# Rotary attention of a two-layer perceiver: from token-by-feature to feature-by-token projections

## The diff under test

q, k and two more copies of them, with the halves of the features swapped (by weight rows in another order), are projected straight from `XNT`, features on the partitions and 512 tokens in a row. The rotary sum `q*cos + swapped q*sin` is made there, q's on VectorE and k's on ScalarE (bias) and GpSimd, so nothing is transposed for the scores. The softmax of a block subtracts its maximum on VectorE and takes one exponential over 128x128. v is weighed by 16 products a block, on the 32 partitions of each sequence, into PSUM banks that held the projections. v's bias is added behind that, on the heads. The output projections, additions and statistics follow after all blocks' scores. Buffers are doubled or cover all blocks.

```diff
-        xs = sb("xs", [P, TB * P])
...
-        pbd = sb("pbd", [P, TB, BT, S])
...
+        qc, qs, kp, kc, ks = (sb(n, [P, NB]) for n in ("qc", "qs", "kp", "kc", "ks"))
...
+        qr, kr = ([sb(f"{n}{k}", [P, NB]) for k in range(2)] for n in ("qr", "kr"))
...
+        qk_ps = ps("qk_ps", [P, 4, NB])
+        sc_ps = ps("sc_ps", [P, 2, NB])
+        vo_ps = ps("vo_ps", [P, 2, NB])
...
             def project(i):
...
+                for m, (read, n) in enumerate((("q_turned", 2 * i - 1), ("q_turned", 2 * i), ("k_copied", 2 * i - 1), ("k_copied", 2 * i))):
+                    wait(pe, s[read], n)
+                    nc.tensor.matmul(qk_ps[:, m, :], w[:, m * D:(m + 1) * D], XNT[:, i * NB:(i + 1) * NB],
+                                     start=True, stop=True).then_inc(s["qk_mm"], 1)
+                wait(pe, s["v_copied"], i)
                 for t in range(TB):
...
+                    last = nc.tensor.matmul(vo_ps[:, 0, t * P:(t + 1) * P], XNT[:, i * NB + t * P:i * NB + (t + 1) * P],
+                                            w[:, 4 * D:5 * D], start=True, stop=True)
+                last.then_inc(s["v_mm"], 1)
...
             def score(i):
...
+                pe.wait_ge(s["q_roped"], i + 1)
+                pe.wait_ge(s["k_roped"], i + 1)
+                wait(pe, s["shifted"], i - 1)
...
+            def weigh(i):
+                pe.wait_ge(s["pT_ready"], i + 1)
+                pe.wait_ge(s["v_copied"], i + 1)
+                pe.wait_ge(s["k_copied"], 2 * NBLK)
+                if i == NBLK - 1:
+                    pe.wait_ge(s["o_copied"], NBLK - 1)
+                for t in range(TB * i, TB * i + TB):
+                    for b in range(BT):
                         r = slice(S * b, S * b + S)
...
+                        last = nc.tensor.matmul(qk_ps[:, b, S * t:S * t + S], v[r, t, :], prT[r, t, :],
                                                 start=True, stop=True)
...
             project(0)
...
             for i in range(NBLK):
+                if i + 1 < NBLK:
+                    project(i + 1)
                 score(i)
+            for i in range(NBLK - 1):
                 weigh(i)
...
+            for i in range(NBLK - 1):
                 output(i)
...
+            weigh(NBLK - 1)
+            output(NBLK - 1)
...
+            def keys(i):
+
+                for m, a in ((2, kp), (3, kps)):
+                    act.wait_ge(s["qk_mm"], 4 * i + m + 1)
+                    wait(act, s["k_turned"], 2 * i + m - 3)
+                    nc.scalar.activation(a[:, :], qk_ps[:, m, :], ACT.Identity, bias=bT[:, m:m + 1]).then_inc(s["k_copied"], 1)
...
+            def exponential(i):
+                act.wait_ge(s["shifted"], i + 1)
+                nc.scalar.activation(pr[:, mine(i), :], sm[:, mine(i), :], ACT.Exp, scale=D ** -0.5).then_inc(s["exp_done"], 1)
...
+            def rope_keys(i):
+                pool.wait_ge(s["k_copied"], 2 * i + 1)
+                wait(pool, s["k_roped"], i)
+                nc.gpsimd.tensor_tensor(seq(kc[:, :]), seq(kp[:, :]), angle("cosT"), ALU.mult).then_inc(s["k_turned"], 1)
+                pool.wait_ge(s["k_copied"], 2 * i + 2)
+                nc.gpsimd.tensor_tensor(seq(ks[:, :]), seq(kps[:, :]), angle("sinT"), ALU.mult).then_inc(s["k_turned"], 1)
+                pool.wait_ge(s["k_turned"], 2 * i + 2)
+                wait(pool, s["scored"], i - 1)
+                nc.gpsimd.tensor_tensor(kr[i % 2][:, :], kc[:, :], ks[:, :], ALU.add).then_inc(s["k_roped"], 1)
+
+            def add_bias(i):
+                nc.gpsimd.tensor_tensor(X[:, mine(i), :], X[:, mine(i), :], bo[:, :].unsqueeze(1).broadcast_to([P, TB, D]),
+                                        ALU.add).then_inc(s["xb_ready"], 1)
+
             for i in range(NBLK):
...
+                rope_keys(i)
+                add_bias(i)
...
+            def rope_queries(i):
+                dve.wait_ge(s["qk_mm"], 4 * i + 1)
+                wait(dve, s["q_roped"], i)
+                nc.vector.scalar_tensor_tensor(seq(qc[:, :]), seq(qk_ps[:, 0, :]), bT[:, 0:1], angle("cosT"),
+                                               ALU.add, ALU.mult).then_inc(s["q_turned"], 1)
+                dve.wait_ge(s["qk_mm"], 4 * i + 2)
+                nc.vector.scalar_tensor_tensor(seq(qs[:, :]), seq(qk_ps[:, 1, :]), bT[:, 1:2], angle("sinT"),
+                                               ALU.add, ALU.mult).then_inc(s["q_turned"], 1)
+                dve.wait_ge(s["q_turned"], 2 * i + 2)
+                wait(dve, s["scored"], i - 1)
+                nc.vector.tensor_tensor(qr[i % 2][:, :], qc[:, :], qs[:, :], ALU.add).then_inc(s["q_roped"], 1)
...
+            rope_queries(0)
             for i in range(NBLK):
...
+                if i + 1 < NBLK:
+                    rope_queries(i + 1)
+                shift(i)
                 probabilities(i)
...
+            for i in range(NBLK):
                 update(i)
```

More of the change, by code:

```diff
@@ L1359, in rope_attention @@
     sem = lambda n: cx.enter_context(nc.semaphore(f"{name}_{n}"))
-    names = ("xb_ready", "xs_ready", "qkv_mm", "qk_ready", "v_ready", "cos_done", "swap_done", "roped",
-             "qkT_mm", "qkT_copied", "scored", "max_ready", "bias_ready", "exp_done", "rsum_ready", "probs_ready",
-             "pT_ready", "spread", "o_mm", "o_copied", "out_mm", "x_updated")
+    names = ("xb_ready", "qk_mm", "v_mm", "q_turned", "q_roped", "k_copied", "k_turned", "k_roped", "v_copied",
+             "scored", "max_ready", "shifted", "exp_done", "sum_ready", "rsum_ready", "probs_ready",
+             "pT_ready", "o_mm", "o_copied", "out_mm", "x_updated")
     s = {n: sem(n) for n in names}
@@ L1365, in rope_attention @@
     NBLK = T // TB
-    HALF = D // 2
+    NB = TB * P
     with ExitStack() as mem:
@@ L1369, in rope_attention @@
         ps = lambda n, sh: mem.enter_context(nc.psum_tensor(f"{name}_{n}", sh, F32))
-        wqkv, wo, bqkv, bo = (W[n] for n in ("wqkv", "wo", "bqkv", "bo"))
-        xs = sb("xs", [P, TB * P])
[L1372 to L1377, removed]
-        pbd = sb("pbd", [P, TB, BT, S])
-        table = sb("table", [P, 1])
[L1380 to L1384, removed]
+        w, wo, bT, bo = (W[n] for n in ("wqkv", "wo", "bT", "bo"))
+        qc, qs, kp, kc, ks = (sb(n, [P, NB]) for n in ("qc", "qs", "kp", "kc", "ks"))
+        kps = sb("kps", [P, NB])
+        qr, kr = ([sb(f"{n}{k}", [P, NB]) for k in range(2)] for n in ("qr", "kr"))
+        v = sb("v", [P, T, D])
+        nmax, sums, rsum = (sb(n, [P, T]) for n in ("nmax", "sums", "rsum"))
+        sm, pr, prn, prT = (sb(n, [P, T, S]) for n in ("sm", "pr", "prn", "prT"))
+        table = sb("table", [P, 1])
+        oT = sb("oT", [P, T, BT, S])
+        qk_ps = ps("qk_ps", [P, 4, NB])
+        sc_ps = ps("sc_ps", [P, 2, NB])
+        vo_ps = ps("vo_ps", [P, 2, NB])
         block = mem.enter_context(nc.Block())
+        seq = lambda a: a.rearrange("p (n s) -> p n s", s=S)
+        angle = lambda n: con[n].unsqueeze(1).broadcast_to([P, NB // S, S])
+        mine = lambda i: slice(i * TB, (i + 1) * TB)
+        each = lambda a, i: a[:, mine(i)].unsqueeze(2).broadcast_to([P, TB, S])
         @block.tensor
@@ L1393, in project @@
             def project(i):
-                pe.wait_ge(s["xs_ready"], i + 1)
-                wait(pe, s["v_ready"], i)
-                for t in range(TB):
[L1397 to L1408, removed]
+                for m, (read, n) in enumerate((("q_turned", 2 * i - 1), ("q_turned", 2 * i), ("k_copied", 2 * i - 1), ("k_copied", 2 * i))):
+                    wait(pe, s[read], n)
+                    nc.tensor.matmul(qk_ps[:, m, :], w[:, m * D:(m + 1) * D], XNT[:, i * NB:(i + 1) * NB],
+                                     start=True, stop=True).then_inc(s["qk_mm"], 1)
@@ L1410, in score @@
+                wait(pe, s["v_copied"], i)
+                for t in range(TB):
+                    last = nc.tensor.matmul(vo_ps[:, 0, t * P:(t + 1) * P], XNT[:, i * NB + t * P:i * NB + (t + 1) * P],
+                                            w[:, 4 * D:5 * D], start=True, stop=True)
+                last.then_inc(s["v_mm"], 1)
             def score(i):
-                pe.wait_ge(s["qkT_copied"], i + 1)
-                wait(pe, s["exp_done"], TB * i)
+                pe.wait_ge(s["q_roped"], i + 1)
@@ L1413, in score @@
+                pe.wait_ge(s["k_roped"], i + 1)
+                wait(pe, s["shifted"], i - 1)
                 for t in range(TB):
                     for b in range(BT):
-                        r = slice(S * b, S * b + S)
-                        last = nc.tensor.matmul(sc_ps[r, S * t:S * t + S], qkT[:, 2 * t, r], qkT[:, 2 * t + 1, r],
-                                                start=True, stop=True)
+                        at = t * P + S * b
+                        last = nc.tensor.matmul(sc_ps[S * b:S * b + S, i % 2, S * t:S * t + S], qr[i % 2][:, at:at + S],
+                                                kr[i % 2][:, at:at + S], start=True, stop=True)
@@ L1426, in weigh @@
```

(129 more changed lines are left out.)

## The program it belongs to

```python
qkv = x @ w_qkv.T + b_qkv            # x: layer norm of the stream, (64, 32, 128)
Q, K, V = jnp.split(qkv, 3, axis=-1)
# _rope: [x1*cos - x2*sin, x1*sin + x2*cos], x1 and x2 the halves of the 128 features
Q, K = (_rope(Q), _rope(K))
...
logits = jnp.einsum('bqd,bkd->bqk', Q, K) * scale + attn_bias
attn = jax.nn.softmax(logits, axis=-1)
attn_out = jnp.einsum('bqk,bkd->bqd', attn, V)
return attn_out @ w_o.T + b_o
```

## Where the time went without the edit

| | us |
|---|---|
| median of 3 runs (lowest to highest) | 1192.41 (1190.66 to 1194.68) |
| span of the profiled execution | 1197.8 |
| PE busy | 973.7 (81%) |
| DVE busy | 850.5 (71%) |
| ACT busy | 635.5 (53%) |
| POOL busy | 651.2 (54%) |
| the rotary attention, from its first projection to the last statistics | 958.6 to 1032.5 |

### Profiler output for the unedited kernel

The page is one execution under the profiler, slowest core; times in us unless marked ns, Lnnn a source line. Parts: engine busy times, 40 slices in busy tenths (PEclk is TensorE's granted clock), DMA queues, the critical chain, the costliest instruction groups (busy, mean ns, idle before and its releaser), DMA issues. The chain is left out here.

```text
span 1197.8 us, 38794 instructions
## 1 busy us (share of the span) xinstructions
PE 973.7 (81%) x13804; PEld 830.2 (69%) x13805; DVE 850.5 (71%) x1875; ACT 635.5 (53%) x2008; POOL 651.2 (54%) x702
## 2 busy tenths in 40 slices
PE   3799999987799999969698589999999744529983
PEld 2677778776688888855498378877887533519872
DVE  6678787777788888865364768878888756375544
ACT  2788888986323322314241378888888521304330
POOL 4888888884211111112474388888888223017773
PEclk9899999999899999987799699999999767559997
DMA  7110111100300000001012511110110000101124
GB/s 231 37 37 21 35 35 35 35 18 3 158 1 1 0 0 0 0 1 36 13 50 70 213 38 39 36 35 25 28 35 19 3 1 0 36 7 47 50 48 131
DMA packets 24375, 48.15 MB, mean 40 GB/s; under 512 B 4656, under 2 KB 16432, under 8 KB 23664
## 3 DMA queue, kind: packets, MB, share of 16 engines
q1 hardware_dynamic: 20336, 39.08, 11.0%
q0 software_dynamic: 3968, 8.13, 2.7%
HBM read 39.99 MB, written 7.21 MB: 39 GB/s over the span
## 5 line engine op out<-in xcount | busy, mean ns | idle before, releaser
L428 ACT ACTIVATE x_probs<-x_sc,x_nmax 128x257 f32<-128x257 f32 x512 | 236.0, 474 | 66.4 <-DVE x_nmax L495 63.8
L572 PE MATMUL x_sc<-x_kt,x_qbd 128*128 128x257 f32 x1024 | 252.1, 390 | 4.1 <-ACT x_probs L428 2.6
L503 DVE STREAM_TRANSPOSE x_probsT<-x_probs 128x512 f32<-128x512 f32 x256 | 179.5, 701 | 83.1 <-ACT x_probs L428 80.0
L572 PEld LDWEIGHTS x_sc<-x_kt,x_qbd 128*128 128x128 f32 x1024 | 179.1, 191 | 38.9 <-ACT x_probs L428 13.9
L495 DVE TENSOR_REDUCE x_nmax<-x_sc 128x2 f32<-128x514 f32 x256 | 164.7, 673 | 22.0 <-PE x_sc L572 21.2
L307 POOL TENSOR_TENSOR x_qbd<-x_qt,consts 128x512 f32<-128x512 f32 x128 | 136.1, 1063 | 43.5 <-DVE x_qt L449 11.4
L408 ACT COPY cross_vb<-x_vs 32x512 f32<-32x512 f32 x192 | 117.3, 611 | 3.2
L591 PE MATMUL x_oacc<-x_probsT,cross_vb 128*32 128x32 f32 x8192 | 98.0, 199 | 11.7 <-DVE x_probsT L503 10.8
L428 ACT ACTIVATION_READ_ACCUMULATOR x_probs<-x_sc,x_nmax 128x1 f32 x512 | 103.8, 203 | 0.0
L558 PE MATMUL x_pj<-cross_ctx_hl,cross_whi 128*128 128x258 f32 x256 | 81.7, 340 | 25.9 <-POOL cross_ctx_hl L204 23.9
L1190 POOL DMA_INDIRECT f_rows<-inbox,source x62 | 62.9, 1014 | 70.2 <-POOLq L926 48.4
(11 more groups left out here) (219 smaller groups left out, 2059.5 us busy)
## 6 DMA issues: line engine op xcount, KB each, us to landing
cross_ctx_raw<-in_ctx SPq DMA_DIRECT2D x64, 258.0 KB, 3.8
w<-in_f_w SPq DMA_DIRECT2D x1, 3456.0 KB, 13.0
w<-in_f_w SPq DMA_DIRECT2D x1, 3072.0 KB, 10.1
inbox<-rows SPq DMA_DIRECT2D x2, 1024.0 KB, 5.1
rows<-f_outbox SPq DMA_DIRECT2D x8, 256.0 KB, 4.3
w<-in_f_w SPq DMA_DIRECT2D x1, 1728.0 KB, 18.7
a_wqkv<-in_a_wqkv SPq DMA_DIRECT2D x1, 1536.0 KB, 8.9
w<-in_f_w SPq DMA_DIRECT2D x1, 1536.0 KB, 13.3
```

The source lines that it names most:

```text
L428: nc.scalar.activation(probs[q][:, j, :], sc[j // 2][:, j % 2, 0:KV], ACT.Exp, bias=nmax[q][:, j:j + 1], accum_out=sums[q][:, j:j + 1]).th ...
L503: nc.vector.transpose(probsT[q][:, 2 * h:2 * h + 2, :], probs[q][:, 2 * h:2 * h + 2, 0:256]).then_inc(s["p_transposed"], 1)
L572: last = nc.tensor.matmul(sc[j // 2][:, j % 2, 0:KV], qbd[p][:, b, G * j:G * (j + 1), :], KT[p][:, b, 0:KV], start=True, stop=True)
```

## Measured

The edit saved 2.4% of the run time.

The changed kernel takes 1168.49 us (median; 1164.3 to 1169.15) against 1193.55 us before: ratio 0.9761, interval 0.9722 to 0.98, so 24 to 33 us less. The two medians alone differ by 25.1 us (quotient 0.979). The profiled execution's span is 1166.4 us.

What follows compares the result with a forecast made beforehand. The attention stage was taken as bound by a ring of waits, with no engine full. Four blocks at about 6.5 us plus a tail of some 14 us gave 40 us instead of 74, so 1159 us, range 1149 to 1169.

Steps and rivals of the forecast that it cites:

- ring of waits: Rotary attention stage before the change: waits through all engines, once per block, said to bound it at 15 to 16 us a lap.
- The ring is taken apart, and a block costs about 6.5 us: Attention loop: projections run ahead of the softmax, no block's end holds back the next; four blocks at about 6.5 us.
- The term for GpSimd: GpSimd's work in each attention block: four passes of 1.05 us.
- VectorE and GpSimd exclude each other: Attention loop: if the two engines shut each other out throughout, a block costs about 8 us, the stage 46 us.
- The tail takes some 14 us: End of the attention stage: like the last block's 11.9 us with three more output blocks, some 14 us.
- One softmax per block: Softmax in each attention block: four small exponentials go, leaving some 2 us of softmax on VectorE.
- The case for a slower kernel: Attention loop stalls as a ring in four buffers, half clock, about 19 us a block: 1195 us; chance of slower 0.02.

## Review

### Why the prediction was right in direction and too high in gain

**The main cause.** The kernel is faster because the attention stage lost its ring of waits, the chain through all engines that each of the four blocks of sequences had to go round before the next could have its scores. In the profiled executions the stage fell, from layer norm to layer norm, from 81.58 to 50.80 us, and the first lap, from one block's scores to the next block's, from 15.4 to 4.9 us. It took both parts, the layout in which scores need no transposes and no long VectorE passes, and the order that takes every block's scores ahead of any block's ending. With the order alone the stage fell by 11.1 us (kernel 1183.83 against 1195.87 us); with the layout alone and the old order by 0.6 us (1194.84 against 1195.87); with both, and the softmax and weighing (of v by the probabilities) of before, by 33.4 us (1162.04 against 1195.87). The sum of the parts is 11.7 us, so two thirds of the gain belongs to their meeting.

**"The ring is taken apart, and a block costs about 6.5 us."** The ring is gone, and the sum came out: four blocks were forecast at 26 us, and 26.1 us passed from the first projection to the last scores. That the two agree is luck. The laps took 4.9, 5.0 and 5.5 us, and 10.7 us went by before the first scores, with two blocks' projections in them, the first at mostly half clock (5.58 us where 3.7 was forecast). TensorE was forecast to have the most work, near 6 us a block; it was busy for all of 9.90 us of two middle laps, but it ended its projections early and waited 5.04 us for the last block's k. The term for GpSimd was mis-sized: four passes of 1.05 us a block were forecast, and they took 1.26 to 1.74 us each, 5.1 to 5.6 us a block, with almost no gap to the end of the loop (20.20 of 20.52 us busy).

The prediction also gave one reason for the gain where there are two. Removing work was not enough: with the layout alone TensorE waited 7.43 us for the softmax and the spreading and then projected for 6.4 us ahead of scores that could have run. With the projections moved into that wait, the stage was 13.0 us shorter, 11.2 of them from the first scores on. Removing waits was not enough either: with the order alone a ring of 11.3 us was left, bias, the two multiplies of swapped halves (3.45 us) and sum on VectorE, then transposes and projection on TensorE.

**"VectorE and GpSimd exclude each other."** If they did so throughout, the prediction gave a block 8 us and the stage 46 us. The exclusion was seen again (a multiply of 0.29 us took 1.00 us beside a GpSimd pass of 1.27 us), but laps of 4.9 to 5.5 us show that it did not hold throughout. It was a small price: three of GpSimd's 16 passes took 1.73 to 1.74 us, beside VectorE's sum, where most took 1.26 to 1.29 us. Before the change it was a small part too: with GpSimd's cosine multiply put on VectorE the two swapped multiplies fell from 3.45 to 1.29 us and the stage by 3.7 us. The Trainium skill, "SBUF — State Buffer", section "SBUF: two separate sides", says that the two engines share one pair of ports, and that of a VectorE operation with two inputs in SBUF and a GpSimd operation that reads SBUF the first holds the pair for its whole instruction and blocks the other. This trace agrees, with the 3.45 us beside 2.86 us of GpSimd before, and the 1.29 us without it.

**"The tail takes some 14 us."** This term, for the time from the last scores to the last statistics, was too small: 16.74 us. The step that failed is that it was priced from the old last block (11.9 us) and three more blocks' outputs, as if the clock came back. Three blocks' weighing and outputs at full clock are about 6.4 us by rows of these runs (three times 1.09 us, and 3.16 us); they took 5.34 and 5.38 us. After a wait of 5.04 us the last scores began at a granted clock of 0.50, which is 1.2 of 2.4 GHz, and it stayed there through 96 products on 32 rows and 4.97 us of the 24 output products. With the weighing put back on 128 rows, and nothing else, it was at 1.00 for the outputs, and the tail took 13.07 us. So between these two executions weighing on 32 rows, a part of the change, costs 3.7 us in the tail. It saves about 2 us of GpSimd's spreading in the loop, and the stage is 1.5 us shorter without it. The Trainium skill, "TensorE: Matmul & The Clock Gate", section "What's actually happening", says that the clock is halved when TensorE has been idle and full after sustained work. The 128-row tail agrees with its 1.00; the 32-row tail does not fit it as told, at 0.50 for 11.7 us in which TensorE paused for only 0.81 us. That the rows alone make this difference is not shown: it rests on one execution with 32 rows.

**"One softmax per block."** Its saving was never in the sum, and rightly so. With the four exponentials and the spreading back in place the stage was 2.6 us shorter than the changed kernel's; 1.5 us of that is the weighing. The other 1.1 us lies in the tail (12.0 in place of 13.07 us; the loop took 28.3 us in both), where the heads (ScalarE's copies of the weighed v) no longer wait for three blocks together. That points to the heads and not to the softmax, but no run takes the two apart.

**The sum.** A stage of 40 us in place of 74 was forecast, and 42.9 in place of 73.9 us measured. The forecast of 1159 us subtracted 33.4 us, and the medians differ by 25.1 us (24 to 33 by the interval), so 1168.49 us lies only 0.5 us inside the range of 1149 to 1169 us. The profiled stage explains 31 us. The rest of the gap is not settled. Code that the change doesn't touch took 944.5 to 951.6 us ahead of the stage and 161.3 to 165.9 us behind it in the profiled executions of these kernels, and the kernel before ranged from 1190.66 to 1198.26 us beside the change. Its profiled execution, with a span of 1197.8 us, was one of the long ones; that of the changed kernel, 1166.4 us, belongs to a time of 1168.26 us, next to the median. A difference of some 5 us between two medians of this program is within that.

The case for a slower kernel, 1195 us from 19 us a block, adds up only if the tail lies within the blocks: four of 19 us are 76 us, 2 us above the stage before, and with the forecast's own tail beside them it would have been some 1208 us. The laps of 4.9 to 5.5 us exclude it either way.

### What to carry to other kernels

When a stage of several blocks has no full engine, taking work out of its ring helps only if the order of the engines' programs lets the freed time be used: look for long work that stands, in program order, in front of short work that is ready, and put it into a wait. Here, with the new layout, moving the projections into TensorE's wait took 13.0 us off a stage of 81 us, 11.2 of them from the first scores on. Once the ring is gone, ask which engine has no gap left, and what in its program could stand later: here it was GpSimd, with passes that only the tail needs. And price what follows a wait of TensorE at the clock of the rows that follow such waits, not at full clock.

### What the runs showed of the hardware that was not expected

TensorE's clock came back behind 128-row products sooner than behind 32-row ones. After about equal waits (6.08 and 5.04 us), with weighing on 128 rows it was at 0.50 for 2.64 us, rose within the weighing (0.91 in the mean of the next 2.07 us) and was at 1.00 in the outputs. With weighing on 32 rows it stayed at 0.50 through 96 products (5.34 us, TensorE busy throughout) and 4.97 us of the outputs. The number of rows is not all that decides. With only the order changed, the last scores and 128-row weighing ran at 0.50 for 5.65 us, and in the kernel with the projections moved a block's projections on all rows ran at 0.50 for 5.71 us before the clock rose. Behind the stage, where the program is the same, 32 small products of the router took 6.97 us at 0.50 in the changed kernel, and 4.73 us with the clock partly at 1.00 in the kernel with 128-row weighing.

At full clock the two ways to weigh a block take the same time on TensorE: 32 products on 32 rows 1.09 us, 8 passes on 128 rows 1.06 us.
